# A two-block transformer kernel on one core: order of its first norm, gathers, expert-number loads, the passage to its second block and its last evacuation

## The edit

Lines are those of the changed kernel where a row of order is quoted from it.

1. Norm: the power of chunk 0 is not behind the mask `cross_h` any more (GpSimd makes that after its powers); moments run three chunks ahead, at the end of a chunk's work; the shifts of chunk c+2 stand between the two splits of chunk c; two of the stores of normalised rows go ahead of the small loads on SP.
2. Routed experts: `experts` loads one word (six numbers, three steps); it is called in each body behind the first `turn_rows` and then behind `down` in steps 0, 3, 6 and 9. The two sums over 2048 elements become eight over 512 (steps 18 to 25) and one over the eight.
3. Gathers: all go by `slot_i`, with no copy and no wait for it.
4. Attention of batch 1: its finished rows go to `reg_e`, so that x for block two can be loaded while it runs. From step 24 on, VectorE does one row tile's piece in every other step: gate product, sum, statistics for chunk 0, gate product and sum for chunk 1 (20 pieces). SP's loads for them stand between its own loops. The last `combine` comes behind the attention's evacuation.
5. Passage: `norm_x1(0)` on ScalarE comes right behind the last sigmoids; TensorE makes a quarter of the Gram product, then `turn_x(0)`, then the rest; `norm_x1(1)` comes ahead of the feed-forward; a small Gelu ahead of it loads ScalarE's table.
6. SP's `load2(0, 0)` is issued ahead of the last feed-forward store.
7. The last chunk is evacuated and stored in halves.

```diff
@@ routed_experts (PE)
-                        packed[0:1, bass.ds(2 * RU // PACK * g, -(-n // PACK))], engines=(nc.tensor.engine,), min_val=0,
+                        packed[0:1, bass.ds(RU // PAIRS * g + n, 1)], engines=(nc.tensor.engine,), min_val=0,
...
                 def step(c, i, g, more):
-                    if i == 0:
-                        body[0] = experts(g, 2 * (RU + 2) if more else 2 * RU)
-                    es = body[0]
                     if more or i < RU - 3:
                         turn_rows(c + 3, (i + 3) % 4, (RU // 4) * g + (i + 3) // 4)
+                    if i == 0:
+
+                        threes[:] = [experts(g, 0)]
                     if more or i < RU - 2:
-                        gate_up(c + 2, i % 2, es[2 * i + 4:2 * i + 6])
+                        gate_up(c + 2, i % 2, of_pair(threes, i + 2))
...
+                    down(c, i % 2, of_pair(threes, i))
+                    if i % PAIRS == 0 and (more or i < RU - PAIRS):
+                        threes.append(experts(g, i // PAIRS + 1))
@@ gram (PE)
+            gram_part([m for m in range(NB // P) if m % KN < 2], True, False)
             pe.wait_ge(late_out, len(late))
             for b in range(2):
                 turn_x(0, b, s_bank[2 + b])
+            gram_part([m for m in range(NB // P) if m % KN >= 2], False, True).then_inc(gram_mm, 1)
@@ norm (DVE)
             x_moments(0)
-            x_moments(1)
-            shifts(0, 0, ln, 2)
+            x_moments(1, lambda: shifts(0, 0, ln, 2))
+            shifts(1, 1, ln, 2)
+            x_moments(2)
             for c in range(NCH):
                 i = c % 2
-                if c < NCH - 1:
-                    shifts(c + 1, 1 - i, ln, 2)
-                if c < NCH - 2:
-                    x_moments(c + 2)
                 for b in range(2):
                     low_of(c, i, b, s_bank[2 * i:2 * i + 2], xT, X_S, ln["hi"], ln["lo"])
+                    if b == 0 and c < NCH - 2:
+                        shifts(c + 2, i, ln, 2)
...
+                if c < NCH - 3:
+                    x_moments(c + 3)
@@ rows of block two beside the attention (DVE)
+            first_rows = ([lambda m=m: gated_row(0, m) for m in range(G4)] +
+                          [lambda m=m: add_up(0, [m]) for m in range(G4)] +
+                          [lambda m=m: row_stats(0, [m]) for m in range(G4)] +
+                          [lambda m=m: gated_row(1, m) for m in range(G4)] +
+                          [lambda m=m: add_up(1, [m]) for m in range(G4)])
+            ROWS_AT = {S // P + 8 + 2 * n: n for n in range(len(first_rows))}
@@ bank's load (SP)
+            sp.wait_ge(ff_mix.stored[0], ff_mix.st(NCH // 2))
+            sp.wait_ge(q4["qs"], at(NCH - 2))
+            load2(0, 0)
             ff_store(NCH - 1, 1, None, None)
             for i in range(2):
                 sp.wait_ge(q4_st[i], XN0 + 16 * (NCH // 2))
             gate(sp, end_mix(ff_mix))
```

More of the change, by code:

```diff
@@ L749, in _, with out_halves @@
             final = store_mix(bk_mix, out_c, 0, lambda i: fbuf[i])
+            def out_halves(c, i):
+                for h in range(2):
+                    sp.wait_ge(bk_mix.evac_done, at(bk_mix.ch(c)) + h)
+                    sp.dma_start(out_c[c][:, 2 * h:2 * h + 2, :], fbuf[i][:, 2 * h:2 * h + 2, :]
+                                 ).then_inc(bk_mix.stored[i], 16)
             def out_rows(c, i, g, more):
+                if not more and i == 1:
+                    out_halves(c, i)
+                    return
                 final(c, i, g, more)
@@ L1587, in mix @@
                 if at_step:
-                    for j in range(4):
+                    for j in range(2 if store == 1 else 4):
                         at_step(m.nch, j)
-                if store == 1:
-                    store_rows(store, m.nch - 1, 1)
             shared_expert()
@@ L1637, in _ @@
                     before = []
-            gate(act, before)
             gate(act, end_mo)
@@ L2264, in side @@
                     bank_lo(c)
-            add_up(0)
+            shifts(1, 1, q4)
+            combine(S // CW - 1, S // P - 1)
+            for b in range(2):
+                rows_lo2(0, b, s_bank[2 + b])
+            experts_silu(TT - 1, (TT - 1) % 2)
+            dve.wait_ge(gram_hi, 1)
+            low(gram[1][:, :, :], gram_ps, GRAM_S / (K_S * K_S), gram[0][:, :, :], gram_lo)
             gate(dve, before)
```

263 lines of the change are left out of this document (148 added, 115 removed).

## The computation

```python
xn = layernorm(x)                                   # x: [2, 2048, 256] f32
s  = L0_attn(xn)      # q, k with bias and layernorm; sigmoid(q k^T/16 - log 2048) @ v @ Wo + bo; * layerscale
g  = silu(L0_ffn(xn)) # 16 experts, 4 for each row (2 of 4 groups), plus a shared expert
x  = x + s * g
xn = layernorm(x)
s  = L1_attn(xn)      # scores = xn @ k^T over a bank of 2048 rows; gelu(scores / norm * 16) @ v
g  = silu(L1_ffn(xn)) # ternary weights: gelu(xn @ W1t^T + b1) @ W2t^T + b2
x  = x + s * g
```

## The kernel as it stood

| | us |
|---|---|
| Time, median of 3 runs (lowest, highest) | 1285.53 (1285.45, 1286.0) |
| The profiled execution's own time | 1290.11 |
| Its span | 1288.3 |
| TensorE busy in the span | 1226.3 (95%) |
| VectorE, ScalarE, GpSimd busy | 892.1 (69%), 555.7 (43%), 441.4 (34%) |
| Mean granted TensorE clock | 0.982 |

### Its profile

One profiled execution on the slowest core, in us unless ns is written; L12 is line 12 of the kernel. 1 busy time (PEld: TensorE's weight loads), 2 busy tenths in 40 slices (PEclk: granted clock), 3 DMA queues, 4 the chain that ended last, 5 costly groups with the idle time before them and its releaser, 6 DMA issues.

```text
span 1288.3 us, 26740 instructions
## 1 busy us (share of the span) xinstructions
PE 1226.3 (95%) x8985; PEld 873.9 (68%) x8986; DVE 892.1 (69%) x1891; ACT 555.7 (43%) x1043; POOL 441.4 (34%) x407
## 2 busy tenths in 40 slices
PE   4889999999899999999999997999989999999998
PEld 4546667767688888866666665777756666666665
DVE  7798867565467666668889886999745455545554
ACT  5533643333266666656433333666632222222221
POOL 3232777776408450045777762331000000000000
PEclk8899999999999999999999998999989999999999
DMA  8798323333288666521455558442020111101100
GB/s 283 228 385 332 106 99 107 119 125 117 87 269 253 177 190 193 172 90 54 144 155 161 175 170 271 125 137 82 34 83 13 37 50 50 47 2 49 49 18 17
DMA packets 134047, 169.23 MB, mean 131 GB/s; under 512 B 12181, under 2 KB 121898, under 8 KB 131658
## 3 DMA queue, kind: packets, MB, share of 16 engines
q1 hardware_dynamic: 117370, 130.21, 31.0%
q0 software_dynamic: 12368, 33.70, 8.2%
q10 hardware_dynamic: 4224, 4.19, 1.0%
HBM read 84.18 MB, written 83.89 MB: 130 GB/s over the span
## 4 chain that ended last, share of the span: by engine, by line
PE 76%; issue 8%; POOL 8%; DVE 5%; ACT 2%; DMA 1%; DVEq 0%; SPq 0%; POOLq 0%; ACTq 0%
PE bank L1179 26%; PE sums L1226 24%; PE bank L1105 7%; PE sums L1115 4%; PE sums L1193 3%; POOL reg_e L820 3%; PE bank L1085 2%; POOL reg_e L835 2%; PE bank L1022 2%; PE sums L1351 2%; PE sums L1038 1%; POOL xg_d L797 1%; PE sums L1028 1%; PE sums L1057 1%; PE bank L1148 1%
## 5 line engine op out<-in xcount | busy, mean ns | idle before, releaser
L2056 DVE TENSOR_SCALAR reg_w<-reg_w 128x512 f16<-128x512 f32 x320 | 149.8, 468 | 224.5 <-ACT reg_w L1569 223.0
L1226 PE MATMUL sums<-reg_v,reg_w 128*128 128x256 f16 x2304 | 285.2, 274 | 4.1 <-DVE reg_w L1743 4.1
L1226 PEld LDWEIGHTS sums<-reg_v,reg_w 128*128 128x128 f16 x2304 | 226.7, 98 | 72.0 <-DVE reg_w L1743 4.5
L1743 DVE SCALAR_TENSOR_TENSOR reg_w<-reg_w 128x512 f16<-128x512 f32 x320 | 223.1, 697 | 11.0
L1179 PE MATMUL bank<-reg_qk,kbT 128*128 128x512 f16 (+1 forms) x768 | 188.0, 381 | 0.0
L1179 PE MATMUL bank<-reg_qk 128*128 128x512 f16 (+1 forms) x768 | 186.7, 379 | 0.0
L1569 ACT ACTIVATE reg_w<-bank 128x512 f32<-128x512 f32 x128 | 76.5, 597 | 252.2 <-PE bank L1179 245.9
L1569 ACT ACTIVATE reg_w<-bank,nlogs 128x512 f32<-128x512 f32 x128 | 88.0, 688 | 178.2 <-PE bank L1179 174.5
L815 POOL DMA_INDIRECT xg_d<-xr,icol x108 | 115.1, 1066 | 48.4 <-issue 26.4
L1179 PEld LDWEIGHTS bank<-reg_qk,kbT 128*128 128x128 f16 x768 | 75.5, 98 | 64.0 <-issue 1.1
L1179 PEld LDWEIGHTS bank<-reg_qk 128*128 128x128 f16 x768 | 74.6, 98 | 62.7
(11 more groups left out here) (239 smaller groups left out, 1805.1 us busy)
## 6 DMA issues: line engine op xcount, KB each, us to landing
xg_d<-kbT SPq DMA_DIRECT2D x18, 1024.0 KB, 5.3
xin<-xg_d SPq DMA_DIRECT2D x72, 256.0 KB, 2.8
yg_d<-xr SPq DMA_DIRECT2D x72, 256.0 KB, 2.2
reg_qk<-in_L_attn_x_dram SPq DMA_DIRECT2D x8, 512.0 KB, 8.6
sh_d<-xin SPq DMA_DIRECT2D x16, 256.0 KB, 3.1
xr<-xn_d SPq DMA_DIRECT2D x32, 128.0 KB, 2.2
reg_e<-sh_d SPq DMA_DIRECT2D x32, 128.0 KB, 2.6
moe_d<-reg_e SPq DMA_DIRECT2D x32, 128.0 KB
```

The lines of the kernel that those rows point to most:

```text
L1226: mm = pe.matmul(a_bank[2 * i + q // 2][:, (q % 2) * D:(q % 2 + 1) * D], part[:, j % 4, q * P:(q + 1) * P], m.second(y, j), start=(j == 0 ...
L1743: ins = dve.scalar_tensor_tensor(out=out_ap, in0=in_ap, scalar=scale, in1=hi_ap, op0=ALU.mult, op1=ALU.subtract)
L2056: dve.tensor_scalar(ah[:, j % 4, :], att[:, j % 2, :], m.split, None, ALU.mult).then_inc(m.hi_done, 1)
```

## On the chip

The edit saved 1.4% of the run time.

The changed kernel takes 1267.92 us (median of 4 runs, 1267.46 to 1268.58) beside 1285.58 us for the kernel before in the same comparison: a ratio of 0.9857, 95% interval 0.9843 to 0.9870. The forecast was 1269.8 us. The profiled execution took 1268.58 us, its span is 1266.9.

What follows compares the result with a forecast made beforehand. TensorE was taken as the bound, busy 1226.3 of 1288.3 us. Terms -1.5 + 7.4 - 2.1 + 1.0 - 12.6 - 7.0 - 0.9 = -15.7 us gave 1269.8 us from the 1285.53 median; 8-in-10 range 1258.5 to 1279.

Steps and rivals of the forecast that it cites:

- The norm: Start of the kernel: without the mask ahead of the first power, ScalarE starts sooner; -1.5 us, from 0 to -3.
- The expert loads: Routed experts on TensorE: 29 one-word loads cost 14.4 us, the old loads' 7.0 go; +7.4 us.
- the 17 loads: Routed experts: one-word loads behind `down` in steps 3, 6 and 9, at 0.53 us each, 9.0 us.
- rival A: Routed experts: one-word loads are cheap, 0.15 us each; term -2.7, total 1259.7 us; chance 0.23.
- The six pairs: Routed experts: two one-word loads at each body's start, priced at 0.9 us each, 5.4 us.
- The sums: Routed experts: VectorE's two long sums split into quarters no longer stall TensorE; -2.1 us, between 0 and -2.3.
- Beside attention 1: Attention of batch 1: twenty added pieces fit VectorE's free time, but TensorE waits longer in two places; +1.0 us.
- Rival B: Attention 1: the pieces don't fit and VectorE becomes the bound, all 9 us on the path; 1277.8 us; chance 0.08.
- The passage: From batch 1's attention to the feed-forward: `second`'s first matmul at 786.4 instead of 799.03; -12.6 us, between -9 and -13.
- rival C: Passage: another chain holds it, ScalarE's first rows or the Gram halves 6 us late; 1276 us; chance 0.07.
- The bank: Start of the bank attention: the earlier `load2(0, 0)` removes a wait and the lower clock after it; -7.0 us, all or nothing.
- The end: Last evacuation by halves: it starts 0.6 us earlier and the last store is half as large; -0.9 us, between -0.3 and -1.5.

Runs made afterwards that it cites:

- product_later: The kernel before, with GpSimd's first gate product held back until the attention's last evacuation is done: 1283.83 us, ratio 0.9986.
- old_loads: The changed kernel with the expert loads of before, five words at each body's start ahead of `turn_rows`: 1261.42 us, ratio 0.9814.
- scatter_and_store: The changed kernel with the earlier expert loads, scatters without index copies, and SP's chunk 2, chunk 3 and bank-value loads moved behind the gate: 1262.77 us, ratio 0.9793.

## Looking back

### Why the prediction was right

Point by point, against its own terms, in us:

- The norm, -1.5: the first ACTIVATE came at 9.14 (9.3 forecast), and the shared expert starts 2.8 earlier. From there to the projection it is 67.8 to 68.1 us in some traces and 69.2 to 69.5 in others, with either norm (the old one: 67.8 before, 69.4 in `product_later`). This goes with the granted clock from 45 to 50 us: in all twelve traces with the new norm it is 1.00 where the stretch takes 68.0 to 68.1 us (four) and 0.66 where it takes 69.2 to 69.5 (eight). So the gain is 2.8, within my 0 to -3, and 1.6 of it don't show in this pair. The term was mis-sized in the steady chunks: 0.8 of the 2.8 come there, where I expected nothing or some of the gain given back.
- The expert loads, +7.4: measured 6.7. The sum is right, its parts are not, and they made up for each other: that is luck. The step that failed is "I price the 17 loads at the last body's 0.53 each": they cost about 0.2, which is rival A's price (0.15). "The six pairs at 0.9 each" were 1.8 at looped starts and 1.34 at the last: I took the 1.61 us of a looped start for the price of its words and let it go with them. It stays, with words fewer by four. What goes was a little less, too: 1.61 is the dearest start, those at 455 and 488 us in the same trace cost 1.47 and 1.45, and all five sum to 6.4 us in `old_loads`, not 7.0. And the 817 ns in the earlier trace rows are the median of all seven loads; the five of five words have 831.
- The sums, -2.1: 2.2 and 2.5. Beside attention 1, +1.0: 1.0; TensorE's waits for VectorE there are 1.5 us in three places where they were 0.5 in two. Rival B, VectorE as the bound, didn't come: it is busy for 39.2 of 43 us in the fullest chunk.
- The passage, -12.6: 12.3. The mechanism is as told. The wait that is left, 1.31 us, is not from the Gram matrix's low half but from the landing of ScalarE's last store, which holds `norm_x1(1)`: the prediction had this only as a bound ("its buffer must first be stored"), rival C in small. In `scatter_and_store`, where the store lands in time, 0.44 us of the wait are left.
- The bank, -7.0: 7.1. The end, -0.9: 1.1.

With these figures the sum is -17.8 us, and the medians differ by 17.7. The forecast of -15.7 was short mostly by the norm's 1.3 us and the loads' 0.7.

What the prediction missed is the wait before the routed experts. I read it as part of the stage's start that nothing changes. It is 2.8 us and some 1.5 in the steps behind it, and the profiled execution of before had it, and the one of after hadn't. Together about 4.4, which is the 4.6 us by which that execution was slower than the median. That this is the reason for the 4.6 us is an inference, since the median's executions have no trace. I took this difference over as it was, and so, by luck, the slip stayed out of the forecast: without the wait the two traces differ by some 17 us, and the medians by 17.7. The same slip made my expectation of 4.4 us for the loads in `old_loads` wrong: without the wait before it, in `product_later`, the stage of before takes 204.4 us and not 206.1.

### What to carry to other kernels

Before a cost in an engine's instruction stream is priced by the words loaded, take apart what the place costs and what each word adds: here a looped start costs 1.5 to 1.8 us with five words or with one at a time, so splitting the load only added places. When the profiled execution is slower than the median, look for a wait whose releaser ends close to its deadline, since it comes and goes by execution and belongs in no comparison. A transfer that lands late may be held by the others in flight with it, and then issuing it sooner doesn't help.

### What the runs showed of the hardware

- A loop body on TensorE of 12 steps (24 matmuls and as many weight loads a step) ran four times without one packet of instructions; a body of 24 steps was fetched again when it was entered again, and TensorE waited 5.58 us. The Trainium skill, "Runtime: NRT & Kernel Launch", section "Instruction fetch mechanics", says that a taken branch whose target isn't in the window must fetch its page first; the eight packets of about 16 KB in the second pass of the longer body agree, and the four taken branches of the shorter one moved none.
- One word takes 299 to 332 ns to load in most places and 562 to 598 in six of thirty; four took 344, five 631 to 920 in the trace before. This is not in proportion to the words, and the place counts.
- GpSimd's product of 1024 elements in a row made two of VectorE's operations take 3.33 us for 1.29, or four take 4.13 to 4.49 for 2.04, at each of the three places where the two met.
- A store of 512 KB landed after 3.7 us with the DMA engines 0.76 busy, after 5.7 at 0.85, and after 7.6 at 0.92 when it was issued 2 us earlier; with SP's loads held back it landed after 2.9 at 0.67. The share alone doesn't tell it: in `old_loads` it took 5.8 us at 0.78.
